# Splitting the gelu of a mixture-of-experts stage: the low part read from PSUM, on VectorE alone

## The chip, the cores and the metric

The kernel runs on the eight cores of one Trainium2 chip. Each core works on its own share of the batch, 16 of 128 graphs, and the cores do not talk to each other. A time is device microseconds (us) of the slowest core, from one launch. PE is TensorE, DVE is VectorE, ACT is ScalarE, POOL is GpSimd, SP is SyncE, whose queue issues the loads and stores.

## The reference, cut to what matters

Two layers, each a graph attention and a feed-forward network with a residual around both. The change lies in the feed-forward network of the first layer, a mixture of experts over rows of 128 features:

```
shared = gelu(x @ W1s + b1s) @ W2s + b2s
rw = softmax(x @ Wr);  topw, topi = top_k(rw, 2);  mask = the two weights, normalised, over 8 experts
h = gelu(einsum('bsd,edf->bsef', x, W1p) + b1p)
priv = einsum('bsef,efd->bsed', h, W2p) + b2p
x = x + shared + einsum('bsed,bse->bsd', priv, mask)
```

There is one shared expert and eight routed ones, with 128 inputs and 512 hidden values each. The kernel computes all nine for every row and weights them by the mask. The second layer (graph attention, then a slice attention with a state-space model) follows.

## The kernel before, in words

A core has 1,024 rows, as 8 tiles of 128. Four tiles make a group, so there are two groups; names with a dash (A14', H-3') belong to the second. The program has two blocks with a meeting of all engines between them. The first (`first_layers`) holds the first layer of both groups and the second layer's graph attention of group 0. The second (`slices_phase`) holds the rest.

Products are kept close to float32 by splitting: a float32 value is a bf16 high part plus a bf16 low part, and PE multiplies high by high, high by low and low by high.

A unit is one expert on one group, 18 units in all, numbered `E9*g + e`. Its steps:

- H on PE: hidden values, four PSUM banks of 128x512 (`psH[0..3]`, banks 0 to 3), three matmuls a bank (L538 to L540).
- H on ACT: the gelu of each bank in float32 to SBUF (`g32`, two buffers, L658).
- S on DVE: the high part `g_hi` of all 2,048 columns, a cast to bf16 (L759).
- L on DVE and S on POOL: the low part `g_lo` = `g32` - `g_hi`; DVE takes the first 512 columns, POOL the other 1,536 (both through `lower_part`, L353).
- Y on PE: 48 matmuls of 128x128 that bring 512 hidden values back to 128 outputs in one of two banks (`psY`, L554 to L556).
- T on DVE: that bank times the mask, added to X (L780; for the shared expert without a mask, L773).

`g_hi` and `g_lo` have three buffers. Other steps of the first block: A0 to A17 are group norms, attention and routing of the first layer (A2, A13 normalise, L161; their 1/sqrt on POOL is A1, A12; R ranks the experts); C0 to C12 are the second layer's attention; W-e splits the weights of expert e (cast on DVE, L897; low part on POOL, L439; its load on SP waits for the low part two experts before); P0 to P7 prepare weights of the second block; Hot-n are n matmuls on zeros, on PE.

The order of the work on every engine is written out by hand: `FIRST_ORDER` and `LAST_ORDER` hold one list of step names for each engine, and `in_order` calls them one by one. An engine runs its list strictly in order, and each step waits on semaphores for what it needs. PE's next H waits, bank by bank, for the gelu that read the bank:

```
for k in range(FFC):
    after(pe, c.gelu, FFC * (unit - 1) + k + 1)
```

The weight tile `W_x` of P0 lies in the second buffer of `g32`.

Of the kernel before, what the change touches and what calls it, by code (L numbers as in the profile page):

```python
# [71 lines left out]
def after(eng, sem, count):  # L72

    if count > 0:
# [263 lines left out]
def first_layers(nc, m, dram):  # L338
# [16 lines left out]

    with nc.Block() as block:
# [397 lines left out]
        def _(dve):  # L754
            def S(g, e):
                unit = E9 * g + e
                after(dve, u.y_ps, unit - 2)
# [201 lines left out]
            stages = dict(S=S, L=L, T=T, W=W, M2=M2, A0=A0, A1=A1, A2=A2, A4=A4, A5=A5, A7=A7, A9=A9, A11=A11, B11=B11,  # L959
# [882 lines left out]
```

## Time and profile before

| what | value |
|---|---|
| median of 3 runs | 361.43 us (360.92 to 361.59) |
| the profiled execution | 361.42 us |
| its span, slowest core (core 4) | 359.7 us |
| spans of the eight cores | 356.1 to 359.7 us |
| PE busy | 301.0 us (84%) |
| DVE busy | 285.9 us (79%) |
| ACT busy | 167.3 us (47%) |
| POOL busy | 168.4 us (47%) |

The span runs from the first to the last instruction of a core; the profiled execution's own time is 1.7 us longer, for what lies around it. The shares are means over both blocks, which have different limits. The matmuls' busy time is modelled, since they overlap in the array.

### The profile page before, as it was taken

The numbers are of one execution on the slowest core, as the hardware profiler recorded it, in microseconds if no ns is written. First come the engines' busy times: TensorE is split into PE (matmuls) and PEld (weight loads), VectorE is DVE, ScalarE is ACT, GpSimd is POOL, SyncE is SP. The second block draws the span as 40 slices with busy tenths as digits, with TensorE's granted clock in tenths as the row PEclk, the third lists the DMA queues.
The fourth block names the chain that finished last, engine by engine and source line by source line (L and its number), as shares of the span: only waits on it lengthen the run. The fifth ranks groups of instructions, "written<-read, shape, count | busy, mean of one in ns | idle before, by whom it ended". The sixth has DMA issues, their size and how long they took to land. (4 is left out here: it accounts for less than half of the span.)

```text
span 359.7 us, 7388 instructions; the slowest of 8 cores (356.1 to 359.7 us)
## 1 busy us (share of the span) xinstructions
PE 301.0 (84%) x2862; PEld 199.9 (56%) x2894; DVE 285.9 (79%) x588; ACT 167.3 (47%) x296; POOL 168.4 (47%) x131
## 2 busy tenths in 40 slices
PE   7588969967596968699674766998999999999996
PEld 3444456745384565496671654556755547575664
DVE  5748789999799989969959987999577998559720
ACT  2030836646067524576004564679444746413341
POOL 4645265899743876668712130321506121726210
PEclk9585798998789989989879999999999999999999
DMA  6747403100200000400000000000000000000000
GB/s 138 229 111 185 147 2 125 61 1 2 67 3 2 0 2 0 125 4 1 2 0 1 2 3 2 0 16 5 5 1 2 16 0 17 2 24 1 9 9 15
DMA packets 8617, 11.99 MB, mean 33 GB/s; under 512 B 3771, under 2 KB 5317, under 8 KB 8582
## 3 DMA queue, kind: packets, MB, share of 16 engines
q1 hardware_dynamic: 8582, 11.51, 11.8%
q8 instruction: 23, 0.38, 0.4%
q14 instruction: 12, 0.10, 0.1%
HBM read 10.62 MB, written 0.52 MB: 31 GB/s over the span
## 5 line engine op out<-in xcount | busy, mean ns | idle before, releaser
L353 POOL TENSOR_TENSOR g_lo<-g,g_hi 128x1536 bf16<-128x1536 f32 x18 | 60.4, 3360 | 35.9 <-DVE g_hi L759 35.9
L554 PE MATMUL bank<-w_hi,g_hi 128*128 128x128 bf16 x288 | 57.5, 238 | 13.7 <-DVE X L780 4.6
L658 ACT ACTIVATE g<-bank,b 128x512 f32<-128x512 f32 x72 | 44.6, 688 | 29.1 <-DVE g_lo L353 16.0
L555 PE MATMUL bank<-w_lo,g_hi 128*128 128x128 bf16 x288 | 57.4, 238 | 0.0
L556 PE MATMUL bank<-w_hi,g_lo 128*128 128x128 bf16 x288 | 57.2, 238 | 0.0
L554 PEld LDWEIGHTS bank<-w_hi,g_hi 128*128 128x128 bf16 x288 | 31.2, 108 | 15.6 <-issue 15.0
L759 DVE CAST g_hi<-g 128x2048 bf16<-128x2048 f32 x18 | 28.2, 1572 | 4.6 <-PE bank L556 3.4
L555 PEld LDWEIGHTS bank<-w_lo,g_hi 128*128 128x128 bf16 x288 | 31.1, 108 | 0.4
L556 PEld LDWEIGHTS bank<-w_hi,g_lo 128*128 128x128 bf16 x288 | 31.2, 108 | 0.0
L1448 POOL TENSOR_TENSOR swbd<-em_d,rden_d 64x512 f32<-64x512 f32 x8 | 12.3, 1543 | 40.0 <-DVE rden_d L1495 40.0
L539 PE MATMUL bank<-h2lo,w_hi 128*128 128x512 bf16 x72 | 28.8, 400 | 0.7 <-issue 0.2
L1457 POOL TENSOR_TENSOR xd<-xtok,fd 128x512 f32<-128x512 f32 x8 | 10.0, 1249 | 40.0 <-DVE attT_c L1625 40.0
L540 PE MATMUL bank<-h2hi,w_lo 128*128 128x512 bf16 x72 | 28.6, 397 | 0.0
L538 PE MATMUL bank<-h2hi,w_hi 128*128 128x512 bf16 x61 | 24.6, 403 | 2.4 <-POOL w_lo L439 1.7
L439 POOL TENSOR_TENSOR w_lo<-w_stage,w_hi 128x1024 bf16<-128x1024 f32 x9 | 20.3, 2254 | 12.0 <-DVE w_hi L897 12.0
L353 DVE TENSOR_TENSOR g_lo<-g,g_hi 128x512 bf16<-128x512 f32 x18 | 21.1, 1172 | 0.5
L780 DVE SCALAR_TENSOR_TENSOR X<-bank,mask,X 128x128 f32<-128x128 f32 x64 | 17.9, 340 | 3.9 <-PE bank L556 3.5
L1440 POOL TENSOR_TENSOR delta<-diag,dtm 128x512 f32<-128x512 f32 x16 | 18.1, 1152 | 5.2 <-DVE dtm L1558 4.6
L627 PE MATMUL bank<-zeros 128*128 128x512 bf16 x38 | 15.8, 574 | 1.5 <-DVE zeros L900 1.3
L161 DVE TENSOR_SCALAR xh_a<-X,mv_a,rstd_a 128x128 f32<-128x128 f32 x16 | 13.9, 927 | 3.5 <-POOL rstd_a L431 2.1
L1085 PE MATMUL bank<-UT_lo,inw_hi 128*128 128x512 bf16 x40 | 15.2, 379 | 0.6 <-issue 0.5
L1086 PE MATMUL bank<-UT_hi,inw_lo 128*128 128x512 bf16 x40 | 15.2, 379 | 0.0
(297 smaller groups left out, 765.8 us busy)
## 6 DMA issues: line engine op xcount, KB each, us to landing
w_stage<-in_experts SPq DMA_DIRECT2D x9, 512.0 KB, 4.2
inw_stage<-in_in_wT SPq DMA_DIRECT2D x4, 584.0 KB, 4.4
wo_stage<-in_hy_outT SPq DMA_DIRECT2D x4, 256.0 KB, 3.9
X<-in_x SPq DMA_DIRECT2D x2, 256.0 KB, 3.7
out_x<-X SPq DMA_DIRECT2D x8, 64.0 KB, 1.6
adj_a<-in_adj SPq DMA_DIRECT2D x1, 256.0 KB, 4.1
g<-in_W_x SPq DMA_DIRECT2D x1, 256.0 KB
wfx<-in_W_fxT SPq DMA_DIRECT2D x1, 256.0 KB, 5.4
```

Source lines behind the costliest of these rows:

```text
L353: return eng.tensor_tensor(m.g_lo[e % 3][:, chunks, :], m.g32[(E9 * g + e) % 2][:, chunks, :], m.g_hi[e % 3][:, chunks, :], ALU.subtract)
L439: pool.tensor_tensor(m.w_lo[:, e, :], m.w_stage[e % 2][:], m.w_hi[:, e, :], ALU.subtract).then_inc(k_.w_lo, 1)
L538: pe.matmul(psH[k][:], m.w_hi[:, e, f], m.h2hi[:, at], start=True, stop=False)
L539: pe.matmul(psH[k][:], m.w_hi[:, e, f], m.h2lo[:, at], start=False, stop=False)
L540: pe.matmul(psH[k][:], m.w_lo[:, e, f], m.h2hi[:, at], start=False, stop=True).then_inc(c.hidden_ps, 1)
L554: pe.matmul(out, m.g_hi[e % 3][:, k, tok(t)], m.w_hi[:, e, d], start=(k == 0), stop=False)
L555: pe.matmul(out, m.g_hi[e % 3][:, k, tok(t)], m.w_lo[:, e, d], start=False, stop=False)
L556: last = pe.matmul(out, m.g_lo[e % 3][:, k, tok(t)], m.w_hi[:, e, d], start=False, stop=(k == FFC - 1))
L658: act.activation(m.g32[(E9 * g + e) % 2][:, k, :], psH[k][:], ACT.Gelu, bias=m.b1[:, e * FFC + k:e * FFC + k + 1]).then_inc(c.gelu, 1)
L759: dve.tensor_copy(m.g_hi[e % 3][:], m.g32[(E9 * g + e) % 2][:]).then_inc(p.hi, 1)
L780: last = dve.scalar_tensor_tensor(x1, psY[(E9 * g + e) % 2][:, tok(t)].rearrange("p (t o) -> p t o", t=1), m.mask4[:, t, e - 1:e], x1, ALU ...
L1440: last = pool.tensor_tensor(by_head(m.delta[t % 2][d][:]), diag, spread(m.dtm[g % 2][:, t, d * HEADS:(d + 1) * HEADS]), ALU.mult)
```

## The change

ScalarE now runs the gelu twice on each bank: once to the bf16 tile `g_hi` in SBUF, and once in float32 back into the same bank. VectorE forms the low part of every bank from there, one instruction for each bank; GpSimd has no part in it. The float32 tile `g32` is gone, `W_x` has a tile of its own, and one semaphore `lo`, raised once for each bank, takes the place of three. PE's next H waits for the low part of a bank, where it waited for its gelu. The core of the diff:

```diff
-    p = m.space.sems("bp", "hi lo_dve lo_pool")
+    p = m.space.sems("bp", "lo")
...
-            def S(g, e):
-                unit = E9 * g + e
-                after(pool, u.y_ps, unit - 2)
-                after(pool, p.hi, unit + 1)
-                lower_part(pool, g, e, slice(1, FFC)).then_inc(p.lo_pool, 1)
...
                 for k in range(FFC):
-                    after(pe, c.gelu, FFC * (unit - 1) + k + 1)
+                    after(pe, p.lo, FFC * (unit - 1) + k + 1)
...
-                for part in p:
-                    after(pe, part, unit + 1)
+                after(pe, p.lo, FFC * unit + FFC)
...
-                after(act, p.lo_dve, unit - 1)
-                after(act, p.lo_pool, unit - 1)
+                after(act, u.y_ps, unit - 2)
                 for k in range(FFC):
                     after(act, c.hidden_ps, FFC * unit + k + 1)
-                    act.activation(m.g32[(E9 * g + e) % 2][:, k, :], psH[k][:], ACT.Gelu,
-                                   bias=m.b1[:, e * FFC + k:e * FFC + k + 1]).then_inc(c.gelu, 1)
+                    bias = m.b1[:, e * FFC + k:e * FFC + k + 1]
+                    act.activation(m.g_hi[e % 3][:, k, :], psH[k][:], ACT.Gelu, bias=bias)
+                    act.activation(psH[k][:], psH[k][:], ACT.Gelu, bias=bias).then_inc(c.gelu, 1)
...
-            def S(g, e):
-                unit = E9 * g + e
-                after(dve, u.y_ps, unit - 2)
-                after(dve, c.gelu, FFC * unit + FFC)
-                dve.tensor_copy(m.g_hi[e % 3][:], m.g32[(E9 * g + e) % 2][:]).then_inc(p.hi, 1)
...
             def L(g, e):
                 unit = E9 * g + e
-                after(dve, u.y_ps, unit - 2)
-                after(dve, p.hi, unit + 1)
-                lower_part(dve, g, e, slice(0, 1)).then_inc(p.lo_dve, 1)
+                for k in range(FFC):
+                    after(dve, c.gelu, FFC * unit + k + 1)
+                    dve.tensor_tensor(m.g_lo[e % 3][:, k, :], psH[k][:], m.g_hi[e % 3][:, k, :],
+                                      ALU.subtract).then_inc(p.lo, 1)
...
-    m.W_x = m.g32[1][0:HP, 0:HEADS * D // GW, :].rearrange("p a (b d) -> p (a b) d", d=D)
+    m.W_x = tsb("W_x", [HP, HEADS, D])[:]
```

`FIRST_ORDER` is written anew for all five engines; `LAST_ORDER` keeps its lists word for word. One line of the table:

```diff
-    "gpsimd": """K0 P1-0 P1-1 P1-2 P1-3 A1 W-0 W-1 P0-0 W-2 A12 W-3 W-4 S-0 A1' S-1 W-5 W-6 S-2 S-3 P1-4 P0-1 W-7 S-4 P1-5 S-5 W-8
+    "gpsimd": """P1-0 P1-1 P1-2 P1-3 K0 A1 W-0 P0-0 A12 A1' P1-4 W-1 W-2 W-3 W-4 W-5 W-6 A12' P1-5 W-7 W-8 P5-0 P5-1 P6-0 P6-1
```

VectorE near the program's start, before (wa: scores' weights; keep_a, em_a, negmax_a: the mask, the masked scores and the negated row maximum of group 0; w_hi: high part of an expert's weights):

```order
L161 TENSOR_SCALAR xh_a<-X,mv_a,rstd_a 128x128 x4
L915 TENSOR_SCALAR wa<-ones,bank0 128x64 x4
L897 CAST w_hi<-w_stage0 128x1024
L897 CAST w_hi<-w_stage1 128x1024
L802 TENSOR_SCALAR keep_a<-adj_a 128x256
L169 SCALAR_TENSOR_TENSOR em_a<-keep_a,bank6 128x256
L186 TENSOR_REDUCE rowmax_a<-em_a 128x4
L188 TENSOR_SCALAR negmax_a<-rowmax_a 128x4
```

The same place now:

```order
L157 TENSOR_SCALAR xh_a<-X,mv_a,rstd_a 128x128 x4
L781 TENSOR_SCALAR keep_a<-adj_a 128x256
L894 TENSOR_SCALAR wa<-ones,bank0 128x64 x4
L165 SCALAR_TENSOR_TENSOR em_a<-keep_a,bank6 128x256
L182 TENSOR_REDUCE rowmax_a<-em_a 128x4
L184 TENSOR_SCALAR negmax_a<-rowmax_a 128x4
L876 CAST w_hi<-w_stage0 128x1024
L876 CAST w_hi<-w_stage1 128x1024
```

The two casts of expert weights have moved from ahead of the scores to behind them.

GpSimd, from its first expert's low weights on, before (w_lo: low part of an expert's weights; rstd_a: 1/sqrt for a norm, here of group 0's second norm and, below, of group 1's first; g321: the second g32 buffer; near_wide: a mask built in steps):

```order
L439 TENSOR_TENSOR w_lo<-w_stage0,w_hi 128x1024
L439 TENSOR_TENSOR w_lo<-w_stage1,w_hi 128x1024
L491 MEMSET h3hi 128x1024
L492 MEMSET h3lo 128x1024
L495 TENSOR_TENSOR g321<-g321,W_x_end 64x8x127
L439 TENSOR_TENSOR w_lo<-w_stage0,w_hi 128x1024
L435 TENSOR_TENSOR rstd_a<-veps_a,minus_half 128x4
L439 TENSOR_TENSOR w_lo<-w_stage1,w_hi 128x1024
L439 TENSOR_TENSOR w_lo<-w_stage0,w_hi 128x1024
L353 TENSOR_TENSOR g_lo0<-g320,g_hi0 128x1536
```

The same place now:

```order
L425 TENSOR_TENSOR w_lo<-w_stage0,w_hi 128x1024
L477 MEMSET h3hi 128x1024
L478 MEMSET h3lo 128x1024
L481 TENSOR_TENSOR W_x<-W_x,W_x_end 64x8x127
L421 TENSOR_TENSOR rstd_a<-veps_a,minus_half 128x4
L417 TENSOR_TENSOR rstd_a<-veps_a,minus_half 128x4
L443 AFFINE_SELECT near_wide<-near_wide 128x64 x4
L425 TENSOR_TENSOR w_lo<-w_stage1,w_hi 128x1024
L425 TENSOR_TENSOR w_lo<-w_stage0,w_hi 128x1024
L425 TENSOR_TENSOR w_lo<-w_stage1,w_hi 128x1024
```

The low weights of the second expert, which stood second, now stand behind both 1/sqrt steps and the mask steps, and g_lo is gone from the list.

ScalarE, the first unit, now (the unit before had four rows of the form g320<-bank0,b1):

```order
L642 ACT_TABLE_LOAD
L642 ACTIVATE g_hi0<-bank0,b1 128x512
L643 ACTIVATE bank0<-bank0,b1 128x512
L642 ACTIVATE g_hi0<-bank1,b1 128x512
L643 ACTIVATE bank1<-bank1,b1 128x512
L642 ACTIVATE g_hi0<-bank2,b1 128x512
L643 ACTIVATE bank2<-bank2,b1 128x512
L642 ACTIVATE g_hi0<-bank3,b1 128x512
L643 ACTIVATE bank3<-bank3,b1 128x512
```

Each bank now has two instructions on ScalarE, and the bank is their second output.

## Rows read from the trace of the kernel before

**Rows 1.** Three stretches: us, busy by engine (instructions), granted clock, DMA share, GB/s

```profile
0.00:36.00 36.00, 26.97 (x124) 14.71 (x127) 22.65 (x64) 6.35 (x17) 19.19 (x28) 0.73 0.65 166
36.00:188.10 152.10, 121.93 (x1202) 89.77 (x1212) 135.68 (x230) 76.80 (x132) 100.09 (x48) 0.90 0.11 32
188.10:359.70 171.60, 152.13 (x1537) 95.38 (x1556) 127.57 (x295) 84.14 (x147) 49.15 (x56) 1.00 0.03 7
```

**Rows 2.** Groups by form, VectorE, 36 to 188.1: busy us, mean ns, idle before

```profile
L759 DVE CAST g_hi<-g 128x2048 bf16<-128x2048 f32 x18 | 28.2, 1572 | 4.6 <-PE bank L556 3.4 <-ACT g L658 1.2
L353 DVE TENSOR_TENSOR g_lo<-g,g_hi 128x512 bf16<-128x512 f32 x18 | 21.1, 1172 | 0.5
...
L161 DVE TENSOR_SCALAR xh_a<-X,mv_a,rstd_a 128x128 f32<-128x128 f32 x8 | 9.9, 1290 | 2.0 <-POOL rstd_a L435 1.1 <-POOL rstd_a L431 0.9
...
L819 DVE TENSOR_SCALAR ez_a<-z_a 128x512 f32<-128x512 f32 x1 | 0.8, 778 | 0.0
```

**Rows 3.** Line 161 over the whole span: shortest, median, longest in ns

```profile
L161 DVE TENSOR_SCALAR xh_a<-X,mv_a,rstd_a x16: 332/340/3125, 6.8 to 96.8; 128x128 f32<-128x128 f32 x16
```

**Rows 4.** Timeline, 129 to 133 us: start us, duration us, engine, instruction

```profile
129.20 3.09 POOL L353 TENSOR_TENSOR g_lo<-g,g_hi 128x1536 bf16<-128x1536 f32 x1 [2.52 <-DVE g_hi L759]
...
130.28 2.03 DVE L155 TENSOR_SCALAR veps_c<-mv_c 128x4 f32<-128x4 f32 x1
...
132.25 1.67 POOL L511 TENSOR_TENSOR wo_lo<-wo_stage,wo_hi 128x512 bf16<-128x512 f32 x1
132.83 0.68 DVE L787 TENSOR_TENSOR X<-bank,X 128x512 f32<-128x512 f32 x1
```

**Rows 5.** Line 353, who waited for it: us, times

```profile
  ACT g L658: 17.9, 7
```

**Rows 6.** Groups by form, GpSimd, 36 to 188.1, columns as in rows 2

```profile
L353 POOL TENSOR_TENSOR g_lo<-g,g_hi 128x1536 bf16<-128x1536 f32 x18 | 60.4, 3360 | 35.9 <-DVE g_hi L759 35.9
...
L439 POOL TENSOR_TENSOR w_lo<-w_stage,w_hi 128x1024 bf16<-128x1024 f32 x4 | 9.7, 2418 | 5.3 <-DVE w_hi L897 5.3
...
L457 POOL TENSOR_SCALAR_AFFINE_SELECT near_wide<-near_wide 128x64 f32<-128x64 f32 x4 | 2.9, 757 | 0.0
```

**Rows 7.** Groups by form, ScalarE, 36 to 188.1, columns as in rows 2

```profile
L658 ACT ACTIVATE g<-bank,b 128x512 f32<-128x512 f32 x72 | 44.6, 688 | 29.1 <-DVE g_lo L353 16.0 <-PE bank L540 10.3 <-POOL g_lo L353 1.9
...
L733 ACT CAST inw_hi<-inw_stage 128x1168 bf16<-128x1168 f32 x4 | 4.6, 1161 | 0.0
...
L742 ACT CAST wo_hi<-wo_stage 128x512 bf16<-128x512 f32 x4 | 2.5, 618 | 0.1
```

**Rows 8.** Timeline of ScalarE, 66 to 71 us

```profile
66.15 0.77 ACT L695 ACTIVATE attT_a<-bank 64x256 f32<-64x256 f32 x2 [1.96 <-PE bank L598]
66.93 1.28 ACT L658 ACT_TABLE_LOAD   x1
68.23 2.42 ACT L658 ACTIVATE g<-bank,b 128x512 f32<-128x512 f32 x4
```

**Rows 9.** Timeline of the program's head, 11 to 32 us

```profile
11.89 2.10 DVE L897 CAST w_hi<-w_stage 128x1024 bf16<-128x1024 f32 x1 [0.65 <-DMA w_stage<-in_experts]
...
15.21 2.78 DVE L188 TENSOR_SCALAR negmax_a<-rowmax_a 128x4 f32<-128x4 f32 x1
...
27.62 3.17 PE L627 MATMUL bank<-zeros 128*128 128x512 bf16 x7
...
28.97 2.90 DVE L161 TENSOR_SCALAR xh_a<-X,mv_a,rstd_a 128x128 f32<-128x128 f32 x4 [0.27 <-POOL rstd_a L435]
...
31.93 1.11 PE L611 MATMUL bank<-ident,xh_a 128*128 128x128 f32 x4 [1.14 <-DVE xh_a L161]
```

**Rows 10.** Timeline, first Y of the program and last T of the first block

```profile
47.49 0.23 PE L554 MATMUL bank<-w_hi,g_hi 128*128 128x128 bf16 x1
...
50.12 0.22 PE L556 MATMUL bank<-w_hi,g_lo 128*128 128x128 bf16 x1
...
186.03 1.13 DVE L780 SCALAR_TENSOR_TENSOR X<-bank,mask,X 128x128 f32<-128x128 f32 x4 [0.88 <-PE bank L556]
```

More of the change, by code:

```diff
@@ L102 @@
-    "sync": """K0 W-0 W-1 K1 P5-0 W-2 K2 W-3 W-4 P6-0 P1-0 W-5 W-6 P6-1 P0-0 K3 W-7 P5-1 W-8 P5-2 P7-0 P5-3 P1-1 P6-2
-        P6-3""",
+    "tensor": """Hot-12 Hot-1 Hot-1 K1 A3 A4 A6 Hot-7 A7 A8 Hot-6 P0-0 Hot-8 Hot-3 A14 A15 Hot-2 H-0 A3' H-1 Y-0 H-2 Y-1 A18 H-3
+        A4' A19 H-4 A6' Y-2 Y-3 A7' A8' H-5 Y-4 H-6 Y-5 A14' H-7 A15' Y-6 H-8 Y-7 H-0' Y-8 A18' H-1' Y-0' A19' H-2' C3
+        Y-1' H-3' C4 H-4' Y-2' H-5' C6 Y-3' Y-4' H-6' C8 Y-5' H-7' Y-6' H-8' Y-7' C12 Y-8'""",
+    "scalar": """K0 A3 E6 A6 A7 A10 A14 A15 A16 H-0 A3' P3-0 H-1 H-2 M0 A18 H-3 H-4 P3-1 E6' A6' P6-0 A7' P5-0 P5-1 A10' H-5 H-6
+        A14' P3-2 H-7 A15' P2-0 A16' H-8 H-0' A18' P6-1 H-1' H-2' P4-0 C3 M0' H-3' H-4' C6 P5-2 H-5' P5-3 C7 H-6' C8
+        H-7' H-8' P6-2 C12 P6-3""",
@@ new lines @@
+    "gpsimd": """P1-0 P1-1 P1-2 P1-3 K0 A1 W-0 P0-0 A12 A1' P1-4 W-1 W-2 W-3 W-4 W-5 W-6 A12' P1-5 W-7 W-8 P5-0 P5-1 P6-0 P6-1
+        P0-1 C1 P5-2 P4-0 P5-3 Z0 C10 P6-2 P6-3""",
+    "vector": """K0 A0 A1 A2 A4 K1 A5 W-0 W-1 A7 A9 A11 B11 A12 P1-0 P1-1 A13 W-2 A0' A15 A16 A1' A17 A2' L-0 P3-0 R-0 W-3 L-1
+        R-1 L-2 C4 P1-2 A4' W-4 L-3 M2 A5' T-0 T-1 P3-1 W-5 W-6 T-2 L-4 A7' T-3 A9' A11' B11' A12' W-7 L-5 P1-4 A13' W-8
+        L-6 T-4 T-5 L-7 A16' A15' A17' T-6 R-0' L-8 R-1' T-7 L-0' T-8 C0 C1 L-1' P2-0 C2 M2' T-0' L-2' L-3' T-1' C5 L-4'
+        T-2' T-3' L-5' P1-3 C7 T-4' L-6' T-5' C9 L-7' C10 T-6' C11 L-8' C12 T-7' T-8'""",
@@ L104 @@
+    "sync": """K0 K1 W-0 W-1 K2 K3 P6-0 W-2 P1-0 P6-1 P0-0 P5-0 W-3 P5-1 W-4 W-5 W-6 W-7 W-8 P6-2 P7-0 P1-1 P5-2 P5-3 P6-3""",
 }
@@ L350, in first_layers @@
     w_in = [k_.w0, k_.w1]
-    def lower_part(eng, g, e, chunks):
-        return eng.tensor_tensor(m.g_lo[e % 3][:, chunks, :], m.g32[(E9 * g + e) % 2][:, chunks, :], m.g_hi[e % 3][:, chunks, :],
-                                 ALU.subtract)
     with nc.Block() as block:
@@ L521, in Z0 @@
                     pool.sem_clear(sem)
-            stages = dict(K0=K0, S=S, A1=A1, A12=A12, W=W, P0=P0, P1=P1, P4=P4, P5=P5, P6=P6, Z0=Z0)
+            stages = dict(K0=K0, A1=A1, A12=A12, W=W, P0=P0, P1=P1, P4=P4, P5=P5, P6=P6, Z0=Z0)
             in_order(FIRST_ORDER["gpsimd"], stages | second_layer_gpsimd(pool, m))
@@ L957, in P3 @@
                 dve.tensor_tensor(m.rows[:], m.rows[:], m.parts[k][:], ALU.subtract).then_inc(w.left, 1)
[L959 removed]
+            stages = dict(L=L, T=T, W=W, M2=M2, A0=A0, A1=A1, A2=A2, A4=A4, A5=A5, A7=A7, A9=A9, A11=A11, B11=B11,
                           A12=A12, A13=A13, A15=A15, A16=A16, A17=A17, R=R, K0=K0, K1=K1, P1=P1, P2=P2, P3=P3)
@@ new lines @@
+    "scalar": """Fa-0 Fe-0 Fe-1 Fa-1 C3' Fa-2 Fc-0 Fe-2 C6' Fa-3 Ft-0 C7' Fe-3 Ft-1 Fc-1 C8' Ft-2 Fc-2 C12' Fc-3 Fa-0' Fe-0' DT
+        Fe-1' Fa-1' X-0 Ft-3 Xs-0 Fa-2' X-1 De X-2 Ft-0' Fe-2' Fc-0' Xs-1 Xs-2 X-3 X-4 Ft-1' Xs-3 DA Xs-4 Fa-3' Fe-3'
+        Sx-0 Sx-1 Ft-2' Sx-2 Sx-3 Fc-1' Ft-3' Fc-2' Z-0 Z-1 Fc-3' Z-2 X-0' Z-3 Sq-0 Sc-0 DT' Xs-0' Sc-1 Sq-1 X-1' Sd-0
+        X-2' Se-0 Xs-1' Sc-2 Xs-2' X-3' De' X-4' Sd-1 Xs-3' DA' Xs-4' Sq-2 Sx-0' Sx-1' Se-1 Sx-2' Sq-3 Sd-2 Sc-3 Sd-3
+        Se-2 Se-3 Z-0' Sx-3' Sq-0' Z-1' Sc-0' Sc-1' Sd-0' Z-2' Sq-1' Se-0' Sc-2' Sd-1' Z-3' Sq-2' Se-1' Sq-3' Sc-3'
+        Sd-2' Se-2' Sd-3' Se-3'""",
@@ new lines @@
+    "gpsimd": """C1' Fe-0 Fe-1 Fe-2 Fe-3 C10' Fe-0' Fe-1' Pd-0 Fe-2' Fe-3' Sb-0 Pd-1 Sb-1 Pd-2 Pd-3 Sq-0 Sb-2 Sb-3 Sq-1 Sq-2 Sq-3
+        Sb-0' Pd-0' Pd-1' Pd-2' Sb-1' Pd-3' Sb-2' Sq-0' Sb-3' Sq-1' Sq-2' Sq-3'""",
+    "vector": """C0' C1' Fa-0 Wz-0 C2' C4' Fa-1 Fe-0 Wz-1 Fe-1 Fb-0 Fa-2 C5' Fc-0 Fb-1 Fa-3 C7' Fe-2 Fe-3 Fb-2 C9' Fc-1 C10' C11'
+        Fc-2 Fb-3 C12' Fc-3 Fa-0' DT Fa-1' D1 Fe-0' Fe-1' X-0 Fb-0' D2 Fb-1' X-1 Fa-2' X-2 Fe-2' Fc-0' D3 X-3 X-4 Fa-3'
+        Fb-2' Sm-0 Fe-3' Sm-1 Sm-2 Fc-1' Fb-3' Fc-2' Sa-0 Fc-3' Sm-3 Sa-1 Sy-0 Sy-1 X-0' DT' Sc-0 Sa-2 Sc-1 D1' X-1'
+        X-2' Sy-2 D2' Sc-2 X-3' D3' X-4' Sg-0 Sa-3 Sm-0' Sy-3 Sm-1' Sc-3 Sa-0' Sg-1 Sg-2 Sg-3 Sa-1' Sy-0' Sm-2' Sy-1'
+        Sc-0' Sa-2' Sc-1' Sm-3' Sa-3' Sy-2' Sg-0' Sc-2' Sy-3' Sc-3' Sg-1' Sg-2' Sg-3'""",
@@ L1760, in program @@
         wsb = m.scratch.sb
-        m.g32 = two(wsb, "g32", [P, FFC, GW])
         last_weights_loads(wsb, m, dram)
```

41 lines of the change are left out of this document (6 added, 35 removed).

## The prediction, made before the changed kernel ran

> **What bounds the kernel now.** I read the table by stretches first. The kernel has two blocks with a meeting of all engines between them at 188.1 us. The change touches only the first block, and the second one starts from the same idle state whenever the first ends, so its 171.6 us are carried over unchanged [rows 1]. Inside the first block the experts begin at 36.0 us, and from there to 188.1 VectorE is busy for 135.7 of 152.1 us, 89%. PE has 121.9, ScalarE 76.8, GpSimd 100.1. VectorE's list comes next: the two steps that split the gelu, g_hi and its own quarter of g_lo, take 28.2 and 21.1 us, and small instructions are strangely dear, the normalisation of a 128x128 tile 1,290 ns on average [rows 2] where its cheapest copy takes 332 [rows 3]. The timeline says why. While GpSimd formed its 1536 columns of the low part (129.20 to 132.29), an add of four elements on VectorE lasted 2.03 us, to 132.31. Right behind it VectorE added a PSUM bank to X in 0.68 us while GpSimd ran wo_lo beside it, undisturbed [rows 4]. So an instruction of VectorE that reads two tensors in SBUF, or streams SBUF to SBUF, waits for GpSimd here, and one that takes one operand from PSUM does not. VectorE is the bound, and part of its time is waiting for GpSimd. ScalarE, in turn, waited 17.9 us for the low part, seven times [rows 5].
>
> **The change part by part.**
>
> *GpSimd loses its step S.* That is 18 times 3,360 ns, 60.4 us of its 100.1 [rows 6]. Of its time in the stage 39.7 remain, and four weight halves more come into it (8 instead of 4, 2.4 us each), so about 49.
>
> *VectorE loses S and the old L and gains 72 new L.* Out go 28.2 + 21.1 = 49.3 us. A new L has one operand in a PSUM bank, 512 wide; the nearest row is the add of a bank to X, 0.68 us [rows 4]. 72 of them make 49.0 at most; back to back, instructions of this length overlap a little, and I take 46. That swap alone is worth 3 us. What VectorE gains is in the rest, 86.4 us: for the 18 lines that wait for GpSimd I took the excess over the shortest copy of the same shape. It sums to 39.6 us; xh_a is the largest (9.9 us busy for eight that overlap a little at 0.33), ez_a nearly the smallest (0.8 busy in all) [rows 2, 3]. If all of that goes, VectorE needs 86.4 - 39.6 + 46 = 92.8 us; if none, 132.4. GpSimd's work halves, so I let half of the excess stay: 112 us.
>
> *ScalarE gains 72 activations.* A run of four takes 2.42 us and one 0.69, so the second and later ones cost (2.42 - 0.69) / 3 = 0.577 [rows 7, 8]. A unit of eight is 0.69 + 7 x 0.577 = 4.73 us, 18 units 85.1 in place of 44.6. The order also groups exponentials: in ScalarE's instruction order the stage had 9 table loads and now has 7, 1.28 us each [rows 8]. ScalarE: 76.8 - 44.6 + 85.1 - 2.6 = 114.7 us. It becomes the busiest engine. In the trace a load starts 0.01 us behind the end of the instruction before it (66.15 + 0.77), and the gelu follows it after 0.02 [rows 8]. The Trainium skill (ScalarE: Activation LUTs, What ACT_TABLE_LOAD costs) puts a drain of about 1,380 ns beside each load; by that figure seven loads would add an estimated 9.7 us, and the trace shows no such gap. No row shows an engine other than PE writing PSUM. From below, the cast of 512 columns, 618 ns, is 0.07 us under the gelu's 688 [rows 7]; 72 times that is 5 us less. From above, reading and writing one bank could take turns: 1,168 columns took 1,161 ns and 512 took 618 [rows 7], so 512 columns stream in 424 ns and the second pass would cost 0.577 + 0.424 = 1.00 us. I take 0.577, the row of the same function from the same bank.
>
> *TensorE waits longer for a bank.* H of the next unit had to wait for one gelu of a bank; now it waits for two and for VectorE's subtraction from it. Behind H in PE's queue stands Y of the unit before, and behind that everything. For one bank the round is three matmuls, 1.27 us of ScalarE and 0.68 of VectorE, against 4.73 us that ScalarE needs for a unit, so four banks cover it as long as VectorE comes promptly. Work of PE itself is unchanged: 121.9 us at a mean clock of 0.90, 110 at full clock [rows 1].
>
> *The order.* At the head, VectorE no longer casts two expert weights ahead of the first scores. The second of these lasted 2.10 us and the row maximum's sign change behind it 2.78, both behind GpSimd; the second normalisation took 2.90, where four copies at 0.33, overlapping, need 1.1 [rows 3, 9]. These three would give 2.1 + 2.6 + 1.8 = 6.5 us. From below: three more zero matmuls of 0.43 us (seven took 3.17) now stand in PE's queue ahead of the second transposes; if that queue holds back everything, the start is 1.3 us later. But those transposes, at 31.93, were still waiting for VectorE's normalisation [rows 9], so the queue has slack, and I take 4.4, two thirds of the 6.5: the experts start at 31.6 instead of 36.0. Against that, the second expert's low weights now come on GpSimd behind the second group's rstd and four mask steps: 2.9 + 2.4 us [rows 6] from about 1.7 into the stage, when that rstd is done, so H-1 starts near 7.0. ScalarE is done with unit 0 at 5.8 and waits 1.9 us, and about 1.1 more in unit 2, as VectorE's fourth weight cast waits for its load ahead of L-1.
>
> *The sum.* ScalarE's 114.7, less 3.3 that lies in the tail, plus 1.5 to the first full bank, 3.0 of those waits, and a tail of 0.7 (L), 2.8 (Y) and 1.1 (T) [rows 10]: 120.5 us with no other stall. The bound engine of before stood still for 11% of its stage; with that share 114.7 becomes 128.6. Three engines at 110 to 115 us in one fixed order will not run without stalls, so I go nearer the second: 127. End of the block 31.6 + 127 = 158.6, against 188.1: 29.5 us less. The profiled execution took 361.42 with a span of 359.7, and the median of the runs is 361.43, so the predicted time is 361.4 - 29.5 = 332 us. The ends for it alone: all 6.5 us won at the head and no stalls, 29.5 + 120.5 = 150.0, gives 323; a start at 34.5 and 130 us of stage give 338.
>
> **The rivals.**
>
> *The bank is held too long (343).* All 17.9 us of ScalarE's waiting for the low part remain, because VectorE serves L between long detours. Of these my 127 holds 6.5 as stalls, so 11.4 come on top. For it: L now releases PE's bank as well as Y. Against: VectorE's detours are the ones that were long by GpSimd.
>
> *VectorE stays the bound (354).* The excess stays in full, 132.4 us, at the same 89% 148.8: the end is at 180.4 and 7.7 us are won. It would need the small instructions to wait for something other than GpSimd's step S.
>
> *Writing back into the bank is dear (368, slower).* At 1.00 us for the second pass ScalarE needs 114.7 + 72 x 0.424 = 145.2 us, at 89% 162.8, the end at 194.4. It decides from where ScalarE's sum exceeds 0.89 x (188.1 - 31.6) = 139.6, that is from 0.92 us a pass. For it speaks only that no row shows such a write. The Trainium skill (ScalarE: Activation LUTs, What happens when an exp ACTIVATE runs) calls a ScalarE write to PSUM faster than one to SBUF; no row here shows it, and by it this rival falls.
>
> *Each table switch drains (342).* That is the rule above, as a mechanism: ScalarE stands still 1.38 us before each of the seven loads. The rows of this trace speak against it.
>
> **How the numbers follow.** Forecast 0.62, bank held 0.18, VectorE still the bound 0.08, dear write 0.06, drains 0.03, below 323 0.03. A measurement of this kernel cannot tell a change under about 0.2%, 0.7 us, from none. All cases but the dear write are faster; of that, a part may land near the old time. Faster 0.93, same 0.02, slower 0.05. The range 323 to 347 holds the forecast, the held bank and the drains.
>
> **What would show it.** In the changed profile: the in-place gelu at 0.6 to 0.7 us, eight in about 4.7; the new subtraction at 0.68 whether GpSimd is busy or not; xh_a and veps near their shortest; ScalarE the busiest engine of the first block, near 115 us; its waits for VectorE under 8 us; the experts' first matmul near 31.6 us and the meeting near 159; the second block still about 171.6. I am wrong if the in-place pass takes 0.9 us or more, if VectorE stays above 125 us in the stage, or if ScalarE waits over 15 us for the low part.

## The result, and the profile after

The changed kernel ran at a median of 332.45 us over four timed executions (324.1 to 336.91), against 361.18 for the kernel before; the ratio of comparable executions is 0.9026, with a 95% interval of 0.895 to 0.9102. In two executions of that median, 336.8 and 336.9 us, two cores ran at a granted clock of 0.89 to 0.90, so the comparison, here and below, goes by executions without that: 0.9026 x 361.2 is 326.0 us. A second series of the same kernel, told below, had a median of 326.3 and a ratio of 0.902 (0.8985 to 0.9056). The change is worth 35 us. The forecast of 332 is 6 us above 326; 326 lies inside the range of 323 to 347, and that the median came out at 332 is a coincidence.

The profiled execution took 324.1 us, its slowest core (core 6) 322.4. The three stretches, as in [rows 1]: the head to the experts' first matmul, the rest of the first block, the second block. Columns are us, then busy us of PE, PEld, DVE, ACT and POOL with their instructions, granted clock, DMA share, GB/s.

```profile
0.00:32.15 32.15, 25.18 (x124) 14.03 (x127) 18.23 (x66) 6.34 (x17) 10.86 (x24) 0.84 0.66 161
32.15:150.84 118.69, 108.48 (x1196) 79.23 (x1212) 98.42 (x264) 113.54 (x202) 40.45 (x34) 1.00 0.15 48
150.84:322.40 171.56, 152.09 (x1537) 95.40 (x1556) 127.49 (x295) 84.16 (x147) 49.27 (x56) 1.00 0.03 7
```

The second block took 171.6 us in both kernels. The head lost 3.9 us and the stage of the experts 33.4; together that is 2 us more than the 35, as this execution is the fastest of its series. In the stage VectorE fell from 135.7 to 98.4, GpSimd from 100.1 to 40.5, ScalarE rose from 76.8 to 113.5, and TensorE's clock from 0.90 to 1.00.

The groups that answer to [rows 2, 6, 7], same stage, with busy us, mean ns and idle us before:

```profile
L743 DVE TENSOR_TENSOR g_lo<-bank,g_hi 128x512 bf16<-128x512 f32 x72 | 46.5, 682 | 9.4 <-ACT bank L643 9.0
L157 DVE TENSOR_SCALAR xh_a<-X,mv_a,rstd_a 128x128 f32<-128x128 f32 x8 | 4.1, 571 | 0.7 <-POOL rstd_a L417 0.7
...
L642 ACT ACTIVATE g_hi<-bank,b 128x512 bf16<-128x512 f32 x72 | 51.2, 711 | 1.7 <-PE bank L526 1.2
L643 ACT ACTIVATE bank<-bank,b 128x512 f32<-128x512 f32 x72 | 49.6, 689 | 0.0
...
L425 POOL TENSOR_TENSOR w_lo<-w_stage,w_hi 128x1024 bf16<-128x1024 f32 x8 | 17.4, 2179 | 19.0 <-DVE w_hi L876 18.8
```

The pass back into the bank is no dearer than the one to SBUF, 689 ns against 711. ScalarE waited 1.7 us ahead of its 72 first passes, and VectorE now waits for ScalarE, not the reverse ([rows 5, 7] had ScalarE waiting for VectorE and GpSimd). The shortest, median and longest subtraction, and normalisation (all 16, as in [rows 3]):

```profile
L743 DVE TENSOR_TENSOR g_lo<-bank,g_hi x72: 669/681/692, 37.0 to 145.8; 128x512 bf16<-128x512 f32 x72
...
L157 DVE TENSOR_SCALAR xh_a<-X,mv_a,rstd_a x16: 333/340/2202, 6.6 to 76.7; 128x128 f32<-128x128 f32 x16
```

The 72 subtractions lie within 23 ns of one another. One normalisation was still held up, by some 1.9 us: the timeline has it among the four that began at 34.10, when GpSimd's low weights began at 34.90. It also has ScalarE's first unit (start, us, engine):

```profile
11.16 0.17 DVE L184 TENSOR_SCALAR negmax_a<-rowmax_a 128x4 f32<-128x4 f32 x1
...
25.91 1.11 DVE L157 TENSOR_SCALAR xh_a<-X,mv_a,rstd_a 128x128 f32<-128x128 f32 x4
...
32.70 1.28 ACT L642 ACT_TABLE_LOAD   x1
33.96 0.85 POOL L443 TENSOR_SCALAR_AFFINE_SELECT near_wide<-near_wide 128x64 f32<-128x64 f32 x4
33.99 0.69 ACT L642 ACTIVATE g_hi<-bank,b 128x512 bf16<-128x512 f32 x1
...
34.10 3.00 DVE L157 TENSOR_SCALAR xh_a<-X,mv_a,rstd_a 128x128 f32<-128x128 f32 x4 [0.67 <-POOL rstd_a L417]
...
34.90 4.21 POOL L425 TENSOR_TENSOR w_lo<-w_stage,w_hi 128x1024 bf16<-128x1024 f32 x2
...
37.99 0.70 ACT L643 ACTIVATE bank<-bank,b 128x512 f32<-128x512 f32 x1
38.56 0.65 ACT L659 COPY hT_a<-bank 128x512 f32<-128x512 f32 x1
39.04 0.29 ACT L709 CAST parts<-rows 1x128 bf16<-1x128 f32 x1
39.23 0.67 ACT L642 ACTIVATE g_hi<-bank,b 128x512 bf16<-128x512 f32 x1
```

The negated row maximum takes 0.17 us where it took 2.78, and the second normalisation 1.11 where it took 2.90 [rows 9]. Unit 0 lasts from 33.99 to 38.69 on ScalarE, 4.70 us for eight passes, and unit 1 follows two small steps without a gap. The stage's end: ScalarE's last gelu begins at 145.05 and takes 0.70, and the meeting is at 150.84. From its first gelu to the end of its last, columns as above:

```profile
33.99:145.75 111.76, 103.52 (x1141) 75.63 (x1154) 93.69 (x244) 109.05 (x196) 37.14 (x31) 1.00 0.16 51
```

ScalarE, the fourth busy column, is idle for 2.7 us of this.

### The profile page after: what moved, and what is told of

It is laid out like the page before. It is cut to its first block, busy times and chain, and to the rows that moved or that the text cites. A ratio compares the mean times of both kernels' runs of the same rounds, so it can differ in the third digit from the quotient of the medians.

```text
span 322.4 us, 7410 instructions; the slowest of 8 cores (318.8 to 322.4 us)
## 1 busy us (share of the span) xinstructions
PE 285.7 (89%) x2857; PEld 188.7 (59%) x2894; DVE 244.1 (76%) x624; ACT 204.0 (63%) x366; POOL 100.6 (31%) x113
## 4 chain that ended last, share of the span: by engine, by line
PE 31%; DVE 12%; issue 5%; POOL 2%; ACT 1%; SPq 1%; DMA 1%; ACTq 0%; POOLq 0%; DVEq 0%
PE bank L1062 6%; PE bank L1063 6%; PE bank L1061 5%; PE bank L1242 2%; PE bank L1285 2%; PE bank L1299 2%; POOL swbd L1425 1%; PE bank L1222 1%; PE bank L1259 1%; PE bank L1191 1%; DVE cv L1555 1%; DVE U L1492 1%; DVE rowmax_d L1458 1%; SPq L1648 1%; PE bank L1126 1%
## 5 line engine op out<-in xcount | busy, mean ns | idle before, releaser
L743 DVE TENSOR_TENSOR g_lo<-bank,g_hi 128x512 bf16<-128x512 f32 x72 | 46.5, 682 | 9.4 <-ACT bank L643 9.0
L642 ACT ACTIVATE g_hi<-bank,b 128x512 bf16<-128x512 f32 x72 | 51.2, 711 | 1.7 <-PE bank L526 1.2
L539 PE MATMUL bank<-w_hi,g_hi 128*128 128x128 bf16 x288 | 49.1, 219 | 0.7 <-DVE g_lo L743 0.5
L643 ACT ACTIVATE bank<-bank,b 128x512 f32<-128x512 f32 x72 | 49.6, 689 | 0.0
L541 PE MATMUL bank<-w_hi,g_lo 128*128 128x128 bf16 x288 | 49.1, 219 | 0.0
L540 PE MATMUL bank<-w_lo,g_hi 128*128 128x128 bf16 x288 | 49.1, 219 | 0.0
L539 PEld LDWEIGHTS bank<-w_hi,g_hi 128*128 128x128 bf16 x288 | 28.2, 98 | 2.3 <-DVE g_lo L743 0.8
L541 PEld LDWEIGHTS bank<-w_hi,g_lo 128*128 128x128 bf16 x288 | 28.2, 98 | 0.0
L492 POOL TENSOR_TENSOR inw_lo<-inw_stage,inw_hi 128x1168 bf16<-128x1168 f32 x4 | 9.6, 2409 | 24.4 <-ACT inw_hi L717 24.4
L1062 PE MATMUL bank<-inw_lo,UT_hi 128*128 128x16 bf16 (+1 forms) x64 | 14.7, 274 | 0.4 <-issue 0.3
```

Of the source, the lines that this page charges most:

```text
L539: pe.matmul(out, m.g_hi[e % 3][:, k, tok(t)], m.w_hi[:, e, d], start=(k == 0), stop=False)
L540: pe.matmul(out, m.g_hi[e % 3][:, k, tok(t)], m.w_lo[:, e, d], start=False, stop=False)
L541: last = pe.matmul(out, m.g_lo[e % 3][:, k, tok(t)], m.w_hi[:, e, d], start=False, stop=(k == FFC - 1))
L642: act.activation(m.g_hi[e % 3][:, k, :], psH[k][:], ACT.Gelu, bias=bias)
L643: act.activation(psH[k][:], psH[k][:], ACT.Gelu, bias=bias).then_inc(c.gelu, 1)
L743: dve.tensor_tensor(m.g_lo[e % 3][:, k, :], psH[k][:], m.g_hi[e % 3][:, k, :], ALU.subtract).then_inc(p.lo, 1)
```

## The experiments

Four theories were in play. **Chain**: taking GpSimd's step away frees VectorE, because VectorE's instructions that read SBUF alone wait for GpSimd and those with an operand in PSUM do not. **Order**: most of the gain lies in the new order of steps. **Held bank**: a bank kept until VectorE has subtracted is dear. **Bound**: ScalarE now sets the pace, against TensorE setting it.

### Path and order apart

*e1_path_only*: the new path, with before's lists. S is dropped; L moves ahead at five places, and Y ahead of H at one, or the kernel would stand still.

```diff
 FIRST_ORDER of before, without S:
-  vector  ... W-6 A5' L-2 A7' ...
+  vector  ... W-6 L-2 A5' A7' ...
-  tensor  ... H-6' C6 Y-2' Y-3' ...
+  tensor  ... Y-2' H-6' C6 Y-3' ...
```

> The new data path with the order of before: S taken out of the lists, and L (five places), Y-2' (one place) moved ahead only where the list would otherwise lock, since a bank is now held until VectorE has read it. Theory A (VectorE was held up by GpSimd's step, the path alone takes that away): most of the gain is there, 333 to 345 us, VectorE's four-element adds at 0.17 us, ScalarE waiting more than the 1.7 us of the changed kernel because the order was not made for it. Theory B (the renewed order is what brought it): 350 us or more.

Measured: 384.6 us, ratio 1.0643 (1.0617 to 1.0669). The stretch of its stage, and its longest waits of TensorE and ScalarE (engine, what it was to make, line, released by: us, times, longest):

```profile
35.60:210.70 175.10, 127.61 (x1212) 83.58 (x1213) 100.31 (x268) 116.93 (x204) 31.74 (x30) 0.88 0.10 28
```

```profile
PE bank L525 <- DVE g_lo L744: 42.4, 25, 6.6
...
PEld bank L525 <- DVE g_lo L744: 29.3, 33, 6.8
ACT g_hi L643 <- PE bank L542: 24.2, 5, 9.9
```

VectorE fell to 100.3 us, much as in the changed kernel, so the chain theory's mechanism is there; yet the kernel is 23 us slower than before, and the band of 333 to 345 is missed by 40. The time lies in the band of theory B, but that theory needs the new lists to be worth the gain by themselves, which e2 tests. No engine is full. TensorE waits for the subtraction in 58 places, weight loads among them.

*e2_order_only*: the new lists with the old path (S put in on VectorE and GpSimd).

```diff
 FIRST_ORDER of after, with S:
-  vector  ... A2' L-0 P3-0 R-0 W-3 L-1 ...
+  vector  ... A2' S-0 L-0 P3-0 R-0 W-3 S-1 L-1 ...
```

> The old data path (one gelu to float32 in SBUF, cast on VectorE, low part on VectorE and GpSimd) with the new order: S stands ahead of each L on VectorE, and on GpSimd at the places where its input is ready. Theory A: VectorE's stage stays full of waits for GpSimd, 350 us or more. Theory B: 335 us or less. Either way the experts start near 32 us, as in the changed kernel, since the head is that of the new order.

Measured: 366.0 us, 1.0128 (1.0059 to 1.0197). The order theory falls: the new lists alone cost 1%. VectorE is still busy for 123 us of a stage of 159, and TensorE waits for GpSimd's low part:

```profile
PE bank L550 <- POOL g_lo L349: 27.1, 8, 9.8
```

In these two runs neither half of the change is worth anything without the other; together they save 10%.

### What makes the new path slow in the old order

*e7_old_order_bank_free*: e1, but the second gelu goes to SBUF, VectorE subtracts from there, and TensorE's next H waits for the gelu again. The SBUF tile has two buffers, so ScalarE has one wait more.

```diff
-  after(pe, p.lo, FFC * (unit - 1) + k + 1)
+  after(pe, c.gelu, FFC * (unit - 1) + k + 1)
...
+  after(act, p.lo, FFC * (unit - 1))
...
-  act.activation(psH[k][:], psH[k][:], ACT.Gelu, bias=bias)
+  act.activation(m.g32[unit % 2][:, k, :], psH[k][:], ACT.Gelu, bias=bias)
...
-  dve.tensor_tensor(m.g_lo[e % 3][:, k, :], psH[k][:], m.g_hi[e % 3][:, k, :],
+  dve.tensor_tensor(m.g_lo[e % 3][:, k, :], m.g32[unit % 2][:, k, :], m.g_hi[e % 3][:, k, :],
```

> The kernel with the new path in the old order (384.6 us), but the second gelu goes to a float32 tile in SBUF, and TensorE's next hidden values wait for the gelu of a bank, as before the change, and no longer for VectorE's subtraction. Theory A, the bank held until VectorE has subtracted is what made that kernel slow (71.7 us of TensorE's waits name it): at least half of the 23 us above the kernel before goes, 355 to 372 us. Theory B, ScalarE's gelu waiting for a low or high part's buffer, which TensorE frees late (24.2 us of waits), is what made it slow: the time stays above 378 us.

*e8_old_order_five_buffers*: e1 with five buffers of g_hi and g_lo.

```diff
-  after(act, u.y_ps, unit - 2)
+  after(act, u.y_ps, unit - 4)
...
-  act.activation(m.g_hi[e % 3][:, k, :], psH[k][:], ACT.Gelu, bias=bias)
+  act.activation(m.g_hi[(E9 * g + e) % 5][:, k, :], psH[k][:], ACT.Gelu, bias=bias)
```

> The kernel with the new path in the old order (384.6 us), with five buffers instead of three for the high and the low part, so that ScalarE's gelu waits for the products of the unit five back and not three back; the bank is still held until VectorE has subtracted. Theory A, the held bank made it slow: the time stays above 378 us. Theory B, the buffers made it slow: the 24.2 us of ScalarE's waits for them go, and the time falls to 355 to 370 us.

Measured: e7 354.2 us, 0.9801 (0.9772 to 0.9831); e8 1.0443 (1.041 to 1.0476), which is 377 us. In e7 ScalarE's gelu is what TensorE waits for, up to 1.8 us at a time, where it was up to 6.8:

```profile
PEld bank L525 <- ACT g L645: 32.6, 39, 1.8
...
PE bank L525 <- ACT g L645: 15.8, 38, 1.4
```

The held bank costs about 30 us in that order: e7 is 30 us below e1, although its subtraction, with both operands in SBUF, takes 815 ns where it took 684. Two more buffers win 7; that run missed the band of the held-bank theory by 1 us, so a small part is theirs (e7 came out 1 us below its own band). With the bank free, the old order with two passes and no step S is 2% faster than before, so what made e1 slow is the hold and not the second pass. The rival "bank held too long" of the prediction is a real mechanism. In the new lists it hardly shows: in the changed kernel the waits of TensorE's H for the subtraction are short.

```profile
PEld bank L524 <- DVE g_lo L743: 4.3, 9, 0.8
...
PE bank L525 <- DVE g_lo L743: 2.2, 2, 1.2
```

### GpSimd against VectorE

*e3_gpsimd_load_back*: the changed kernel, plus GpSimd's old step as a dummy, 18 subtractions of 128x1536 on a tile that nobody reads.

```diff
+  def S(g, e):
...
+      after(pool, c.gelu, FFC * unit + FFC)
...
+      pool.tensor_tensor(m.extra16[:], m.extra32[:], m.extra32[:], ALU.subtract).then_inc(c.extra, 1)
```

> The changed kernel, and on GpSimd 18 instructions of the size of the old step S (128x1536, two inputs in SBUF), whose result nobody uses. Theory A (GpSimd's work lengthens VectorE's small instructions): VectorE's 98.5 us in the stage rise by 20 to 30, its low-part instructions stay at 0.68, ScalarE waits for it, 332 to 345 us. Theory C (with the low part read from PSUM VectorE has enough slack, 20 us, for GpSimd's work not to matter): 324 to 328 us, as the changed kernel.

Measured: 0.9718 (0.9673 to 0.9763), which is 351.2 us. Stretch, and groups of VectorE:

```profile
29.70:175.50 145.80, 117.25 (x1213) 81.07 (x1212) 124.78 (x264) 114.78 (x202) 91.73 (x52) 0.94 0.12 39
```

```profile
L752 DVE TENSOR_TENSOR g_lo<-bank,g_hi 128x512 bf16<-128x512 f32 x72 | 45.9, 692 | 8.2 <-ACT bank L652 8.1
...
L157 DVE TENSOR_SCALAR xh_a<-X,mv_a,rstd_a 128x128 f32<-128x128 f32 x8 | 7.9, 1049 | 0.7 <-POOL rstd_a L426 0.7
L867 DVE TENSOR_TENSOR hit<-rw,top 128x32 f32<-128x32 f32 x4 | 4.7, 1184 | 0.1
```

51 us more of GpSimd, on which nothing waits, make VectorE 26 us busier and the kernel 25 us slower. The subtractions from PSUM stay at 692 ns; a comparison of 32 columns goes from 193 to 1,184. So 25 of the 35 us go when GpSimd gets its old load back: in this order they hang on its being quiet. The dummy also stands ahead of GpSimd's own work, but that was not late: each low weight of the experts was done at least 1.3 us before its unit's H began. VectorE's rise lies in my band of 20 to 30 us; the time is 6 us above my upper end of 345.

*e6_low_from_sbuf*: the changed kernel, second gelu to SBUF, subtraction from there, waits unchanged.

```diff
-  dve.tensor_tensor(m.g_lo[e % 3][:, k, :], psH[k][:], m.g_hi[e % 3][:, k, :],
+  dve.tensor_tensor(m.g_lo[e % 3][:, k, :], m.g32[unit % 2][:, k, :], m.g_hi[e % 3][:, k, :],
```

> The changed kernel, but the second gelu goes to a float32 tile in SBUF (two buffers) and VectorE's subtraction reads that tile, so it has two operands in SBUF and none in PSUM; waits and order are the same. Theory A, a subtraction with two SBUF operands waits for GpSimd and one with a PSUM operand does not: those of the 72 that meet GpSimd's work become longer, the mean rises from 682 to 800 ns or more and VectorE from 98.5 to 107 us or more in the first stage; the time rises to 328 to 336 us. Theory B, where the operand lies does not matter: the mean stays at 0.65 to 0.72 us, and the time at 324 to 328. The price of the second gelu itself tells what writing into PSUM costs against SBUF: 689 ns there, 711 for the bf16 pass to SBUF.

Measured: 336.7 us, 0.9325 (0.9305 to 0.9346). Groups of three engines:

```profile
L743 DVE TENSOR_TENSOR g_lo<-g,g_hi 128x512 bf16<-128x512 f32 x72 | 60.8, 886 | 7.4 <-ACT g L643 7.2
...
L643 ACT ACTIVATE g<-bank,b 128x512 f32<-128x512 f32 x72 | 51.7, 717 | 0.0
...
L425 POOL TENSOR_TENSOR w_lo<-w_stage,w_hi 128x1024 bf16<-128x1024 f32 x8 | 20.4, 2562 | 22.3 <-DVE w_hi L876 22.1
```

And the shape of it:

```profile
L743 DVE TENSOR_TENSOR g_lo<-g,g_hi x72: 677/684/2879, 38.1 to 158.2; 128x512 bf16<-128x512 f32 x72
```

The median is as before; those that meet GpSimd take up to 2.9 us, and GpSimd's low weights grow by 0.38 us each, so both sides pay. The operand in PSUM is worth 11 us here; ScalarE's second pass to SBUF takes hardly any part in that, as each pass begins 0.57 us after the one before in both kernels. The time is 0.7 us above my band, the other numbers are those of theory A. The Trainium skill (SBUF — State Buffer, Who interferes with whom) has a VectorE instruction with two SBUF inputs contend with a GpSimd instruction that reads SBUF, and one with at most one outside the two-port modes not; 886 against 682 ns in these two kernels, and 692 beside 92 us of GpSimd, agree with it.

### Which engine is the bound

*e4_third_pass*: ScalarE passes a third time over bank 0 of each unit, 10.4 us by the pitch of 0.577.

```diff
+  if k == 0:
+      after(act, c.extra, unit)
+      act.activation(m.extra[:], psH[k][:], ACT.Gelu, bias=bias).then_inc(c.extra, 1)
```

> The changed kernel with one more gelu for the first bank of each unit, to a tile that nobody reads: 18 instructions of 0.577 us, 10.4 us of ScalarE. Theory A (ScalarE alone bounds the stage, 113.5 of 118.7 us busy): all of it comes on top, 333 to 338 us. Theory D (PE and VectorE are as much a bound, the three share the stage): 4 us or less on top, under 330 us.

*e5_weights_on_gpsimd*: ScalarE's P5 and P6 of the first block go to GpSimd.

```diff
-  scalar  ... E6' A6' P6-0 A7' P5-0 P5-1 A10' ...
+  scalar  ... E6' A6' A7' A10' ...
...
+  pool.tensor_copy(m.inw_hi[:, k, :], m.inw_stage[k % 2][:]).then_inc(w.inw_hi, 1)
```

> The changed kernel (fast runs near 326 us, ratio 0.903), with the eight preparations of the second block's weights that ScalarE still does in the first block (four casts of 1168 columns, four scalings and four casts of 512 columns, about 10 us) done by GpSimd, which was busy for 40 of 119 us there. Theory A, ScalarE is now the bound: it falls from 113.5 to about 104 us, TensorE (108.5) is next, so the time comes out at 318 to 323 us, a ratio of 0.88 to 0.894. Theory B, GpSimd's work costs VectorE more than ScalarE wins: the load put back on GpSimd cost 26 us for 51 us of work, so some 16 us more of it cost about 8: 328 to 336 us, a ratio above 0.907.

*e10_late_work_to_vector*: P5-2, P5-3 and P6-1 go to VectorE, into gaps of it.

```diff
-  vector  ... T-0' L-2' L-3' T-1' C5 L-4' T-2' T-3' ...
+  vector  ... T-0' L-2' P6-1 P5-2 L-3' T-1' C5 L-4' T-2' P5-3 T-3' ...
```

> The changed kernel, with three weight preparations of ScalarE in the later half of the stage (two casts of 1168 columns, one scaling and cast of 512, 3.7 us) done by VectorE in gaps where it waits for ScalarE or TensorE, and nothing more for GpSimd. Theory A, ScalarE is the bound, and the attempt with GpSimd won nothing only because GpSimd's work held VectorE up: 2 to 3.7 us less than the changed kernel, a ratio of 0.893 to 0.898. Theory B, TensorE sets the pace whatever ScalarE does: less than 1 us either way, 0.900 to 0.906.

*e11_casts_to_vector_too*: the same, and VectorE casts g_hi of banks 2 and 3 in units 12, 14 and 15.

```diff
+  if unit in CAST_BY_VECTOR and k >= 2:
+      dve.tensor_copy(m.g_hi[e % 3][:, k, :], psH[k][:]).then_inc(p.hi, 1)
...
```

> The same, and in three units of the later half where VectorE waits for ScalarE bank by bank (units 12, 14 and 15) VectorE also casts the high part of banks 2 and 3 from the bank, so that ScalarE passes over six banks only once: 3.5 us less for ScalarE, some 4 us more for VectorE. Theory A, ScalarE is the bound: another 2 to 3.5 us less, a ratio of 0.884 to 0.892. Theory B, TensorE sets the pace: within 1 us of the kernel before it. A third way: VectorE's longer hold of those banks makes TensorE's next hidden values late, and the time rises by 1 to 3 us.

*e9_after_again*: the changed kernel beside them.

> The changed kernel unaltered, on the same chip as the next three, so that differences of one per cent can be read. Both theories: 324 to 328 us, a ratio near 0.903.

Measured: e4 332.6 us, 0.9201 (0.9184 to 0.9217); e5 329.3 us, 0.9099 (0.9046 to 0.9152); e10 325.8 us, 0.9017 (0.8987 to 0.9046); e11 326.6 us, 0.9039 (0.9017 to 0.906); e9 326.3 us, 0.902 (0.8985 to 0.9056).

More work on ScalarE is felt: 6.5 of 10.4 us, two thirds, which is below the band of theory A (333 to 338) and above that of theory D (under 330). Less is not: e10 and e11 took work off it, won nothing, and lie in the bands of theory B. The theory that ScalarE alone is the bound falls. The stretches of e10 and e11 over the stage:

```profile
33.29:151.72 118.43, 109.15 (x1212) 79.48 (x1212) 101.33 (x268) 110.39 (x198) 40.84 (x33) 1.00 0.15 48
```

```profile
33.25:153.36 120.11, 109.37 (x1212) 79.37 (x1212) 104.91 (x274) 107.11 (x192) 40.87 (x33) 1.00 0.15 47
```

Against 113.5, ScalarE got lighter by 3.1 and 6.4 us, and the stage did not get shorter by more than 0.3. The work put on VectorE is hardly what TensorE waits for: its matmuls waited 3.0 us for the subtraction in the changed kernel, 3.5 in e10 and 4.4 in e11, so the third way of e11 has a small part at most. ScalarE's waits for TensorE, 1.2 us in the changed kernel, take the place; e10, then e11:

```profile
ACT g_hi L642 <- PE bank L526: 3.9, 4, 1.8
```

```profile
ACT g_hi L644 <- PE bank L527: 8.1, 6, 2.8
```

In the later half TensorE has no room. Ten-us stretches of the changed kernel, then of e10 (PE is the first busy column, ACT the fourth):

```profile
95.00:105.00 10.00, 9.79 (x103) 7.22 (x103) 9.53 (x30) 9.12 (x16) 3.40 (x3) 1.00 0.31 113
105.00:115.00 10.00, 9.85 (x96) 5.92 (x95) 6.31 (x10) 9.93 (x20) 0.00 (x0) 1.00 0.01 2
```

```profile
95.00:105.00 10.00, 10.00 (x124) 8.04 (x121) 9.69 (x35) 8.81 (x16) 1.02 (x1) 1.00 0.25 101
105.00:115.00 10.00, 10.00 (x101) 6.50 (x100) 7.91 (x16) 9.01 (x17) 2.65 (x2) 1.00 0.01 2
```

The two engines are a pair, each full at nearly the same load. e5 has this and something more: its ScalarE fell to 104.8 us, and still its stage took 121.5. Its VectorE is 4 us busier, in the routing among others (rw, two elementwise steps, 464 ns on average in the changed kernel):

```profile
L850 DVE TENSOR_TENSOR rw<-logits,top 128x32 f32<-128x32 f32 x2 | 2.3, 1126 | 0.1
```

That is what theory B of that run expected. The 3 us between it and the changed kernel are no more than the two intervals allow, so a loss is likely but not measured. No version tried is faster than the changed kernel.

### The head

*e12_head_back*: the casts of the first two experts' weights go back ahead of the scores.

```diff
-  vector  K0 A0 A1 A2 A4 K1 A5 W-0 W-1 A7 ...
+  vector  K0 A0 A1 A2 K1 W-0 W-1 A4 A5 A7 ...
```

> The changed kernel with one piece of the order undone: VectorE casts the first two experts' weights ahead of the first scores again, as before the change. The prediction took 4.4 us for the new order at the head, of 6.5 at most and a loss of 1.3 at least. Theory A, the casts ahead of the scores are what that was for: the experts start 2 to 5 us later, 328 to 331 us, a ratio of 0.908 to 0.917. Theory B, the head gained by the thinner queue of GpSimd and not by the casts' place: less than 1 us, 0.900 to 0.906.

Measured: 0.916 (0.9135 to 0.9185), which is 330.9 us, 5 us above the changed kernel of the same series. The timeline of VectorE:

```profile
15.28 2.43 DVE L876 CAST w_hi<-w_stage 128x1024 bf16<-128x1024 f32 x1 [2.09 <-DMA w_stage<-in_experts]
17.64 1.96 DVE L781 TENSOR_SCALAR keep_a<-adj_a 128x256 f32<-128x256 int32 x1
...
20.62 0.17 DVE L184 TENSOR_SCALAR negmax_a<-rowmax_a 128x4 f32<-128x4 f32 x1
```

The row maximum's sign change is ready at 20.8, where it was ready at 11.3. The second cast waits 2.1 us for its load, so the scores stand behind a transfer. On the slowest core the experts start at 38.5; in the changed kernel at 32.2, and at 34.3 in the second series. Over the eight cores they start at 34.2 to 38.5, at 28.5 to 32.2 and at 27.5 to 34.3; before, at 34.7 to 36.6.

Two things limit this. SyncE's new list issues the two loads 1.8 us later than before's (5.87 against 4.08), so the 5 us are the price of the casts' place in the new lists, and not its share of what the head won. And in the changed kernel the same cast still waits for its load, now ahead of the division by the softmax's sum (rden_a):

```profile
15.41 2.21 DVE L876 CAST w_hi<-w_stage 128x1024 bf16<-128x1024 f32 x1 [2.33 <-DMA w_stage<-in_experts]
17.53 0.16 DVE L790 RECIPROCAL rden_a<-den_a 128x4 f32<-128x4 f32 x1
```

The sign change came 6.7 us sooner than before (18.0), that division only 2.2 (19.7).

## Why the prediction was right, and where not

- **Second block carried over**: right, 171.6 us.
- **ScalarE's sum**: right, 113.5 us against 114.7, with seven table loads; the write into the bank costs 689 ns, and eight passes take 4.70 us against 4.73. "Writing back is dear" falls, and "each table switch drains" too: in the changed kernel the load ends at 33.98 and the gelu starts at 33.99. The Trainium skill (ScalarE: Activation LUTs, Step-by-step: what each stage is for; the prediction names the section before it) calls PSUM the faster destination for ScalarE. A single pass bears that out, 689 ns there against 717 for float32 to SBUF in the same order (e6), though the kernel before took 688 to SBUF; ScalarE's throughput does not, as a pass begins 0.57 us after the one before in all three.
- **VectorE**: mechanism right, size off. I let half of the 39.6 us excess stay (112 us); of it 6 stayed at most (98.4 against 92.8). The excess did not shrink in proportion to GpSimd's work: of the 40.5 us that GpSimd still does (49 forecast), 27 lie beside VectorE's reads of PSUM, where before it was 13 of 100. VectorE was not the bound either way, so its own sum cost nothing.
- **The head**: 4.4 us taken for the order; in the profiled executions the experts started 3.9 us earlier on the slowest core, and core by core 2.5 to 7.6, with a median of 5.4. Undoing the place of the casts alone costs 5 us. The mechanism was too narrow: I saw the casts and the sign change behind GpSimd, and not that the second cast also holds what stands behind it until its load has landed. Since the stage and the second block take 290.3 us on the slowest core of either series (32.2 + 290.3 = 322.4 and 34.3 + 290.3 = 324.6), what differs between them is the head.
- **The stage**: 127 us forecast, 118.7 measured, and most of the 8 us is one term, the stalls. "Three engines at 110 to 115 us in one fixed order will not run without stalls" gave 6.5 us, and the waits of units 1 and 2 another 3.0. From ScalarE's first gelu to the end of its last it was idle for 2.7 of 111.8 us, so all waits and stalls together are 2.7 us where I had 9.5. The waits of units 1 and 2 did not come: the four mask steps took 0.85 us, not the 2.9 of [rows 6], the second expert's low weights were done 4.9 us into the stage, and unit 1 follows unit 0 on ScalarE without a wait. The idle share of the bound engine of before (VectorE, 11%) was no measure for ScalarE. A smaller slip: I added 1.5 us to the first full bank, of which 0.3 were left, as the first table load fills that time and was in the 114.7 already.
- **"ScalarE becomes the busiest engine"**: right, and yet it is not the bound by itself. TensorE's 110 us at full clock stood in my list only as unchanged work; e10 and e11 show it as the other half of the bound.
- **Bank held**: I priced it at 11.4 us and took the VectorE detours that GpSimd lengthens for its cause. In the old order it costs 30 us with GpSimd quiet, so detours that are not lengthened, in the wrong places of the list, are enough.

What stays open: whether other lists for TensorE would let the lighter ScalarE of e11 win anything. It wasn't tried.

## What to carry to other kernels

Two engines that read the same memory can slow each other where neither waits for the other's result: sum, for each small instruction of the bound engine, the excess over its own shortest copy, and look at what the other engine does at that time. A path that lengthens a buffer's hold (here a bank, from one reader to two) may need the order of steps changed with it; here each half, tried alone, was slower than what it replaced. And before a stall share is carried from the old bound to the new one, ask whether what held up the old one is still there.

## What the runs showed of the hardware that was not expected

- ScalarE reads and writes the same PSUM bank in place at no extra cost: 689 ns for 128x512 float32, 711 for bf16 to SBUF, 688 (before) and 717 (e6) for float32 to SBUF, and in a row of passes each begins 0.57 us after the one before, whichever it is.
- The meeting of VectorE and GpSimd costs both sides: low weights of 128x1024 take 2.18 us on GpSimd in the changed kernel, and 2.56 where VectorE's subtractions have both operands in SBUF (e6). Not all of GpSimd's work does it: at 34.1 us three of the mask steps, 0.24 us each, ran beside three normalisations of VectorE that took 0.33 to 0.36.
- TensorE's granted clock went with the waits: 0.90 in the stage of before, a mean of stretches at 0.50 and at 1.00, its two levels (1.2 and 2.4 GHz), with TensorE idle for 30 of 152 us; 0.88 in e1, idle for 47 of 175; 1.00, the upper level, in the changed kernel, idle for 10 of 119. The same matmuls were busy for 121.9, 127.6 and 108.5 us (109.8 in the second series), so where TensorE waited more, its work also took longer.
